# Attention with a feed-forward block on one core: order of ScalarE's copies in a unit, and places of three kinds of loads

## The edit

In a unit ScalarE takes the side job's result (the tanh of a hidden part, the high half of a projection, the transposed reciprocals) after the first exponential and ahead of the copy of the transposes; before, it came after that copy. The ternary chunks are 9/4 units apart, where they were 5/2. The load of weight chunk 5 moves ahead of the second pair of the first stacks, that of chunk 6 ahead of the first unit, and the load of the first feed-forward tile from one unit to three units ahead of its output projection.

```diff
--- before.py
+++ after.py
@@ -785,10 +785,10 @@
             for a in range(2):
                 if u < UNITS:
                     exponentials(act, u, a)
+                if a == 0:
+                    scalar_take(act, u - 1)
                 if 0 <= u - LAG < UNITS:
                     evacuate(act, u - LAG, a)
-                if a == 0:
-                    scalar_take(act, u - 1)
             for w in W_HI_AT.get(u, ()):
                 split_w_hi(act, w)
             if u in (FIRST_X1_SLOT - 1, FIRST_X1_SLOT):
@@ -1301,10 +1301,12 @@
             if p:
                 load_first_stack(sp, p - 1, 0)
         load_first_stack(sp, 5, 0)
+        load_w(sp, 5)
         for p in range(6):
             load_first_stack(sp, p, 1)
             if p in (0, 3):
                 store_job(sp, 6 + p // 3)
+        load_w(sp, 6)
         for u in range(END):
             if u - 2 in SLOT and SLOT[u - 2][0] == "projection":
                 store_job(sp, SLOT[u - 2][1])
@@ -1330,7 +1332,7 @@
             if u == FFN_AT:
                 load_ffn_weights(sp)
             for t in range(NTILE):
-                if u == out_slot(t) - (3 if t else 1):
+                if u == out_slot(t) - 3:
                     load_tile(sp, t)
                 if u == tile_base(t) + PERIOD + 6:
                     store_tile(sp, t)
@@ -1379,7 +1381,8 @@
         if w < 5:
             continue
         first = JOB_SLOT[W_FIRST[w]]
-        load.setdefault(max(0, first - 6), []).append(w)
+        if w > 6:
+            load.setdefault(max(0, first - 6), []).append(w)
         if m < MATS:
             users = [k for k in range(w % W_RING, w, W_RING) if W_LIST[k][2] < MATS]
             free = JOB_SLOT[W_LAST[users[-1]]]
@@ -1405,7 +1408,7 @@
 
 
 def tern_at(k):
-    return TOTAL_SLOT + 5 + 5 * k // 2
+    return TOTAL_SLOT + 5 + 9 * k // 4
 
 
 def chunk_load_at(n):
```

## The program it belongs to

```python
q1, k1, q2, k2, v = (heads(x @ w.T) for w in (q1_w, k1_w, q2_w, k2_w, v_w))
attn1 = softmax(q1 @ k1.T / sqrt(32))
attn2 = softmax(q2 @ k2.T / sqrt(32))
x = layernorm(x + ((attn1 - lam * attn2) @ v) @ o_w.T)
# s = mean(|w|); ternary(w) = clip(round(w / s), -1, 1) * s
h = silu(x @ ternary(w1).T) * (x @ ternary(w3).T)
return layernorm(x + h @ ternary(w2).T)
```

## The kernel as it stood

| | before |
|---|---|
| time, median of 3 runs | 1305.18 us |
| the profiled execution: time, span | 1297.8 us, 1296.0 us |
| busy TensorE, VectorE, ScalarE, GpSimd | 1198.4, 1005.3, 1014.2, 975.2 us |
| the same from 600 to 700 us | 95.06, 83.92, 88.95, 85.29 us |
| granted clock of TensorE from 500 to 600 us, from 550 to 560 us | 0.88, 0.52 |
| DMA share from 30 to 50 us | 0.93 |

### One profiled run, no edit

The page is one execution under the profiler, slowest core; times in us unless marked ns, Lnnn a source line. Parts: engine busy times, 40 slices in busy tenths (PEclk is TensorE's granted clock), DMA queues, the critical chain, the costliest instruction groups (busy, mean ns, idle before and its releaser), DMA issues.

```text
span 1296.0 us, 30573 instructions
## 1 busy us (share of the span) xinstructions
PE 1198.4 (92%) x11482; PEld 947.7 (73%) x11482; DVE 1005.3 (78%) x1857; ACT 1014.2 (78%) x2009; POOL 975.2 (75%) x649
## 2 busy tenths in 40 slices
PE   9798999899989999689999999999999999998898
PEld 8587787788767777568777777777777777776653
DVE  3488687887979988567888888888888888888543
ACT  3488687877878878578889898898898988998530
POOL 1488587767878888687888888888888888889222
PEclk9799899999999999879999999999999999999999
DMA  7678868685795966917181715253442626160300
GB/s 260 183 224 235 237 193 242 197 216 174 196 267 163 237 228 171 301 41 177 34 180 44 172 56 138 73 130 92 119 119 62 153 54 156 40 157 10 118 1 33
DMA packets 134466, 190.50 MB, mean 147 GB/s; under 512 B 14384, under 2 KB 74800, under 8 KB 133936
## 3 DMA queue, kind: packets, MB, share of 16 engines
q1 hardware_dynamic: 134320, 188.55, 53.3%
HBM read 133.83 MB, written 54.66 MB: 145 GB/s over the span
## 4 chain that ended last, share of the span: by engine, by line
PE 25%; DVE 11%; issue 9%; ACT 8%; DMA 3%; SPq 1%; ACTq 0%; POOL 0%; POOLq 0%; DVEq 0%
DVE nmax L817 6%; PE psum L479 5%; PE psum L435 5%; PE psum L529 4%; PE psum L448 3%; ACT mixT L651 3%; ACT e L643 3%; PE psum L587 3%; PE psum L504 2%; DMA k_st<-qk_parts 2%; PE psum L598 1%; DVE f_half_gate L903 1%; DVE psum L906 1%; ACT f_th L703 1%; DVE f_g_lo L913 1%
## 5 line engine op out<-in xcount | busy, mean ns | idle before, releaser
L817 DVE TENSOR_REDUCE nmax<-psum 128x1 f32<-128x1024 f32 x512 | 623.5, 1218 | 125.2 <-PE psum L435 123.3
L643 ACT ACTIVATE e<-psum,nmax 128x1024 f32<-128x1024 f32 x512 | 573.6, 1120 | 185.6 <-DVE nmax L817 181.3
L1095 POOL TENSOR_TENSOR e<-e 128x1024 f32<-128x1024 f32 x254 | 603.5, 2376 | 21.2
L1092 POOL TENSOR_SCALAR e<-e,coef 128x1024 f32<-128x1024 f32 x254 | 284.2, 1119 | 206.5 <-DVE coef L828 205.5
L435 PE MATMUL psum<-k_st,q_st 96*128 96x512 f32 x1024 | 369.8, 443 | 49.1 <-ACT e L643 30.7
L448 PE MATMUL psum<-ident,e 128*128 128x128 f32 x2048 | 314.4, 276 | 0.1
L448 PEld LDWEIGHTS psum<-ident,e 128*128 128x128 f32 x2048 | 249.8, 142 | 83.7 <-issue 23.2
L651 ACT ACTIVATE mixT<-psum 128x512 f32<-128x512 f32 x512 | 306.6, 599 | 2.7 <-PE psum L448 2.7
L435 PEld LDWEIGHTS psum<-k_st,q_st 96*128 96x128 f32 x1024 | 169.6, 193 | 103.6 <-ACT e L643 37.4
L479 PE MATMUL psum<-mixT,v_st 128*32 128x128 f32 x4096 | 125.6, 275 | 2.5
L479 PEld LDWEIGHTS psum<-mixT,v_st 128*32 128x32 f32 x4096 | 108.4, 110 | 15.3 <-DVE f_g_lo L913 8.1
(11 more groups left out here) (109 smaller groups left out, 1267.3 us busy)
## 6 DMA issues: line engine op xcount, KB each, us to landing
k_st<-qk_parts SPq DMA_DIRECT2D x180, 256.0 KB, 6.1
q_st<-qk_parts SPq DMA_DIRECT2D x192, 128.0 KB, 4.2
q_raw<-in_wff SPq DMA_DIRECT2D x48, 352.0 KB, 4.1
qk_parts<-p_out_lo SPq DMA_DIRECT2D x64, 256.0 KB, 3.1
qk_parts<-p_out_hi SPq DMA_DIRECT2D x64, 256.0 KB, 3.6
p_w_raw<-in_w SPq DMA_DIRECT2D x40, 256.0 KB, 4.0
v_st<-v_rows SPq DMA_DIRECT2D x16, 512.0 KB, 4.1
w_ternary<-q_tern SPq DMA_DIRECT2D x24, 176.0 KB, 4.3
```

The source lines that it names most:

```text
L643: nc.scalar.activation(e[:, n % E_RING, a, :], score_bank[a].rearrange("p b k -> p (b k)"), ACT.Exp, bias=nmax[:, a, n % 2:n % 2 + 1], acc ...
L817: nc.vector.tensor_reduce(nmax[:, a, n % 2:n % 2 + 1], score_bank[a], axis=AX.XY, op=ALU.max, negate=True).then_inc(maxed[a], 1)
L1092: nc.gpsimd.tensor_scalar(e[:, n % E_RING, 1, :], e[:, n % E_RING, 1, :], coef[:, n % SUMS:n % SUMS + 1], 1.0, ALU.mult, ALU.mult).then_in ...
L1095: nc.gpsimd.tensor_tensor(e[:, n % E_RING, 0, :], e[:, n % E_RING, 0, :], e[:, n % E_RING, 1, :], ALU.add).then_inc(blended_pool, 1)
```

## Timing with the edit

Faster: a run takes 1.1% less time than it did.

The changed kernel takes 1289.24 us (median of 4 runs, 1287.89 to 1294.8) against 1304.88 us in the same comparison (4 runs, 1302.41 to 1308.07). The ratio is 0.989, 95% interval 0.9867 to 0.9913: faster by 15.6 us, with 20 us forecast.

A forecast was written before the change was run, and what follows sets the result against it. Beside feed-forward tiles no engine has much slack, and a loop through ScalarE and VectorE sets the unit. Gains of 8 + 7 + 5 = 20 us take 1305 us to 1285 us, range 1269 to 1300 us.

The forecast's parts named there:

- The hidden units: Units beside feed-forward tiles: with the tanh ahead of the copy, each shortens by ScalarE's 0.23 us; 67 times, 15 us.
- 8 of 15 us: About half the tanh gain kept, 8 us, since the copy ends later and TensorE's transposes, already waiting 0.25 us, wait longer.
- The first tile's load: First tile's output projection: asking two units earlier covers TensorE's 7.7 us wait, and the last ternary store moves earlier; 7 us.
- The ternary chunks, put at zero: Denser ternary chunks only move VectorE work, put at zero.
- The weight chunk at the start: Kernel start: earlier request removes ScalarE's 8.87 us and TensorE's 5.88 us waits, but delays first stacks one transfer; 5 us.
- Slower by 200 delayed copies: Some 200 side results delay copies; 0.2 us each is 40 us, less 12 us, about 1333 us; slower by over 0.5%: 0.07.
- the units with projections, counted as zero: Units with projections are long on TensorE, so no gain from the new order was counted there.

## Review

### Why the prediction was right in the sum, and where its steps were not

The forecast was 1285 us, 20 us faster; measured were 1289.24 us, 15.6 us faster. The main cause of the outcome is in two parts of about the same size. ScalarE's order alone took the kernel from 1303.3 to 1298.1 us. The loads and ternary chunks alone took it from the same 1303.3 to 1296.4 us.

**The hidden units: right for four of the six with a tanh.** The prediction read a loop in a unit with a hidden part: tanh, gate, maximum, exponential, copy, tanh. It said that each such unit shortens by the 0.23 us that ScalarE waited, once the tanh goes ahead of the copy, and counted 67 of them, some six in each tile of 12 units. Four of the six shortened, by 0.36, 0.20, 0.32 and 0.19 us. In the other two a value product begins, TensorE sets their length, and they grew by 0.35 and 0.21 us. Two units that the prediction did not count, in which ScalarE takes the transposed reciprocals, shortened by 0.23 us each: VectorE had waited for those too.

**What remains of it: the size was too high, and the reason only a part.** The prediction kept 8 of 15 us, because the transposes would wait longer for the later copy. Six units of a tile gain 1.53 us, but the trace shows only 0.37 us kept in each tile, 4.4 us in 12, and 5.2 us were measured with the new order alone. The transposes do wait longer, but in the sum of a tile TensorE waits less. Its weight loads over one tile of 12 units, before and then after (us in total, times, longest):

```profile
...
PEld psum L448 <- issue: 1.3, 6, 0.3
PEld psum L516 <- DVE o_lo L871: 1.3, 1, 1.3
...
PEld psum L448 <- ACT mixT L651: 0.9, 5, 0.2
PEld psum L435 <- ACT e L643: 0.9, 2, 0.5
PEld psum L516 <- DVE f_g_lo L913: 0.9, 3, 0.3
PEld psum L479 <- DVE f_g_lo L913: 0.7, 2, 0.3
...
```

```profile
...
PEld psum L448 <- issue: 3.2, 7, 0.7
PEld psum L516 <- DVE o_lo L871: 1.1, 1, 1.1
...
PEld psum L479 <- DVE f_g_lo L913: 0.4, 2, 0.3
...
PEld psum L448 <- ACT mixT L651: 0.2, 1, 0.2
...
```

The wait at the transposes (L448, issue) grows from 1.3 to 3.2 us, the others shrink, and the sum of the whole list falls from 7.2 to 6.3 us. What takes the gain back is that TensorE has no time to spare in some units, and there are two kinds of them. In the two in which a value product follows a hidden part its own work sets the length: 4.26 us became 4.61 and 4.47 us. In the unit in which the first down part begins it had no wait before and now waits 0.53 us for the copy, which stands behind two side results; this unit and the next went from 7.94 to 8.26 us, so here the prediction's reason holds.

Leaving out work of TensorE shows both. With half of the down projection left out, that pair of units no longer grew, and the order brought 0.74 us in a tile. With half of the value product and a third of the output projection gone too, the units with a value product no longer grew either: the order brought 1.47 us in a tile, and 12.0 us in the whole (1257.8 to 1245.8 us), although the transposes went on waiting for the copy. A VectorE wait of 24.3 us that disappears is thus worth about 5 us in the full kernel: 20.6 us of it came back as VectorE's waits for TensorE's scores.

The Trainium skill's "Perfetto Trace Analysis", section "Identifying the Most-Contended Engine", judges how near TensorE is to its best by the arithmetic that it does against its peak and by the busy share of its weight loads, and not by that of its matmuls. In the tile above weight loads are busy 38.87 of 51.1 us, 76%, and matmuls 48.74 us, 95%. Neither share showed that some units had no slack. Their own waits, and taking work away, did.

**The first tile's load: the mis-sized step, 7 us forecast.** The 7.7 us wait of the output projection did go (0.8 us). But the tile's load now stands in front of key stacks in the same queue, a key load lands after 12.24 us, and TensorE waits 4.51 us for it: the stall's unit shortened by 3.6 us, from 13.22 to 9.66 us. The prediction did not ask which load would then come last. With this load and the ternary chunks alone the kernel gained 5.2 us (2.9 us to either side), of which a part may be TensorE's clock. The ternary chunks, put at zero, were not tried by themselves; before, the queue waited 2.8 us for their last store ahead of the tile's load, and that wait is gone, so they may have a share in it.

**The weight chunk at the start: right.** 5 us were forecast for the 5.88 us wait less what later stacks cost; with the two early weight loads alone 4.7 us were measured (2.5 us to either side). With the whole change 1.17 and 1.86 us came back as waits for stacks, as the prediction had it, and unit 8 started 4.2 us earlier.

**Slower by 200 delayed copies: came in one place of a tile.** The prediction's way to the other side was that each delayed copy goes straight into the time where TensorE has no slack. The pair of units above shows it, 0.32 us a tile, some 4 us in 12 tiles by this estimate; over the other units of a tile together the time fell. What the new order does in the units with projections, counted as zero, stays open: unit 96 started 1.4 us earlier with it where the loads were moved too, but 5.0 us later where they were not, and half-speed spells of TensorE's clock stand at other places in each run.

### What to carry to other kernels

A wait that a new order takes out of a loop of two engines is a gain only for the units that this loop sets; before counting it, look for the units in which the third engine never waits, since they give the gain back, and take what is now done later there as a cost. Check it by leaving work of that engine out in both orders. A load that is moved ahead in a queue moves everything behind it: read which load then comes last, and count only the difference.

### What the runs showed of the hardware

A key load of the kind that lands in 6.3 us by the median took 12.24 us behind a tile's load and other stacks in the same queue. The loads issued in that queue from 511.8 to 518.3 us took from 6.8 to 12.2 us to land, longer from one to the next but for the step from the tile's to the query stacks (10.0 to 9.7 us). TensorE's granted clock was 0.67 from 530 to 540 us, in the stall of the first output projection, rose to 0.99 in the 10 us behind it, in which matmuls were busy for 8.36 us, and fell again to 0.52, nearly all the lower level of 1.2 GHz, from 550 to 560 us; with the whole change, which shortens the stall, it was 1.00 in that last stretch, and with the loads moved but ScalarE's old order, 0.86.
